# Mask bias formed on ScalarE as Relu of the scaled adjacency, with scores scaled by 2^-90

## What was changed

The query matrix M is scaled by 2^-90 where it is split into parts, so the scores come out scaled by 2^-90. ScalarE writes the bias as Relu(1 - 2^126 adj), which is 1 where adj is 0 and 0 elsewhere. VectorE's masking becomes (score - bias) x 2^90. The bias instruction leaves VectorE's program, where it stood after the masking of a step, for ScalarE's, where it stands after the exponential and ahead of the copies of turned and bounced chunks; its two waits go with it.

```diff
+SMALL = 2.0 ** -90
+STEEP = 2.0 ** 126
...
-                    copy(M[:, :, HI, :], mP).then_inc(m_hi, 1)
+                    nc.scalar.activation(M[:, :, HI, :], mP, ACT.Copy, scale=SMALL).then_inc(m_hi, 1)
...
-                    low(M[:, :, LO, :], mP, M[:, :, HI, :]).then_inc(m_lo, 1)
+                    nc.vector.scalar_tensor_tensor(out=M[:, :, LO, :], in0=mP, scalar=SMALL,
+                                                   in1=M[:, :, HI, :].bitcast(F32), op0=ALU.mult,
+                                                   op1=ALU.subtract).then_inc(m_lo, 1)
...
@@ ScalarE, step @@
                     exponential(a)
+                if live(k, s, -1):
+                    mask_bias(k, s, 1)
                 if of_pe(s, 9) and live(k, s, 9):
                     e = nth_turn(k, s, 9)
                     act.wait_ge(turn_done, e + 1)
...
+            def mask_bias(k, s, ahead):
+
+                t, a = BODY * k + s + ahead, (s + ahead) % BODY
+                if not is_static(k) or t >= 2:
+                    act.wait_ge(masked, t - 1)
+                act.wait_ge(adj_ready, t + 1)
+                nc.scalar.activation(bias[:, a % 2, :], adj[:, a, :], ACT.Relu, bias=one[:, :], scale=-STEEP)\
+                    .then_inc(bias_ready, 1)
...
@@ VectorE @@
-            def mask_bias(k, s, ahead):
-
-                t, a = BODY * k + s + ahead, (s + ahead) % BODY
-                if not is_static(k) or t >= 2:
-                    dve.wait_ge(masked, t - 1)
-                dve.wait_ge(adj_ready, t + 1)
-                nc.vector.tensor_scalar(bias[:, a % 2, :], adj[:, a, :], 0.0, -BIG, ALU.is_le, ALU.mult)\
-                    .then_inc(bias_ready, 1)
...
-                                                   scale=1.0, scalar=-2.0 * BIG, op0=ALU.add, op1=ALU.max,
+                                                   scale=1.0 / SMALL, scalar=-2.0 * BIG, op0=ALU.subtract, op1=ALU.max,
                                                    accum_out=mx[:, u, c:c + 1]).then_inc(masked, 1)
...
-                if live(k, s, -1):
-                    mask_bias(k, s, 1)
...
-            mask_bias(0, 0, 0)
+            nc.vector.memset(one[:, :], 1.0).then_inc(one_ready, 1)
             walk(dve, step)
```

More of the change, by code:

```diff
@@ L785, in attention @@
         veps, rstd = sb("veps_att", [P, 2, 1], F32), sb("rstd_att", [P, 2, 1], F32)
+        one = sb("one", [P, 1], F32)
         scoreP = [ps(f"scoreP{i}") for i in range(4)]
@@ L796, in attention @@
         q_done, q_hi, q_lo = sem("q_done"), sem("q_hi"), sem("q_lo")
-        adj_ready, bias_ready = sem("adj_ready"), sem("bias_ready")
+        one_ready, adj_ready, bias_ready = sem("one_ready"), sem("adj_ready"), sem("bias_ready")
         scores_done, masked, mrow_ready, nmax_ready = (sem(n) for n in
@@ L1113, in late @@
                     late_high(i)
+            act.wait_ge(one_ready, 1)
+            mask_bias(0, 0, 0)
             walk(act, step)
```

## What the kernel has to compute

```python
def gnn(x, adj, W1, W2):
    layer = lambda x, W: relu(concatenate([x, adj @ x], axis=1) @ W)
    return layer(layer(x, W1), W2)

def attention(x, S, W, U):
    S = S + eye(n)
    h = x @ W
    scores = h @ U @ h.T
    mask = S > 0
    att = softmax(where(mask, scores, -inf), axis=-1) * mask
    return (S * att) @ h

x = layernorm(x + gnn(x, adj, W1, W2))
x = layernorm(x + attention(x, adj, W, U))
```

## Baseline

| | before |
|---|---|
| median of 3 runs | 1668.41 us (1665.42 to 1668.83) |
| profiled execution, its own time | 1664.41 us |
| its span in the trace | 1662.2 us |
| TensorE matmul busy | 1613.3 us, 97% |
| VectorE busy | 1150.7 us, 69% |
| ScalarE busy | 744.2 us, 45% |
| GpSimd busy | 628.0 us, 38% |
| granted TensorE clock | 0.999 |

### One profiled run, no edit

How to read it: one execution, slowest core, us unless ns; L and a number is a source line. 1 busy time by engine, 2 the same in 40 slices (tenths; PEclk the granted TensorE clock), 3 DMA queues, 4 the chain that set the end, 5 groups by cost and what they waited for, 6 DMA issues and landing times. The chain is left out here.

```text
span 1662.2 us, 28448 instructions
## 1 busy us (share of the span) xinstructions
PE 1613.3 (97%) x8040; PEld 1347.7 (81%) x8040; DVE 1150.7 (69%) x2483; ACT 744.2 (45%) x1439; POOL 628.0 (38%) x541
## 2 busy tenths in 40 slices
PE   8999999999999999999989999999999999999997
PEld 6888888888888888888878788887777887888875
DVE  5555454555466656666577898788898888888885
ACT  5554444454444444444324444444444444444443
POOL 0000000000000000000038787787777787787784
PEclk9999999999999999999999999999999999999999
DMA  7655555555556565656857767776767767777762
GB/s 290 218 200 188 185 191 180 192 200 190 200 188 221 211 213 177 223 211 215 304 197 225 224 211 227 230 227 216 221 204 219 225 212 221 216 223 225 231 194 67
DMA packets 217839, 349.57 MB, mean 210 GB/s; under 512 B 24000, under 2 KB 135616, under 8 KB 216896
## 3 DMA queue, kind: packets, MB, share of 16 engines
q1 hardware_dynamic: 211024, 333.28, 61.6%
q10 hardware_dynamic: 6768, 15.73, 2.5%
HBM read 280.23 MB, written 68.68 MB: 210 GB/s over the span
## 5 line engine op out<-in xcount | busy, mean ns | idle before, releaser
L436 DVE TENSOR_TENSOR adj_parts<-adj_raw,adj_parts 128x512 fp32r<-128x512 f32 x512 | 350.0, 691 | 316.2 <-ACT adj_parts L297 315.4
L297 ACT ACTIVATE adj_parts<-adj_raw 128x512 fp32r<-128x512 f32 x512 | 320.8, 631 | 393.8 <-PE aggP L574 390.6
L985 POOL TENSOR_TENSOR pm<-pm,adj 128x512 f32<-128x512 f32 x252 | 341.5, 1356 | 129.4 <-ACT pm L1070 129.4
L1296 PE MATMUL accP<-node_x,weight_parts 128*128 128x512 f32 x1008 | 372.0, 406 | 17.1 <-DVE weight_parts L1122 13.7
L285 POOL TENSOR_TENSOR rstd<-veps,neg_half 128x1 f32<-128x1 f32 x32 | 18.0, 563 | 816.8 <-DVE veps L524 816.8
L1298 PE MATMUL accP<-node_x,weight_parts 128*128 128x256 f32 x1008 | 282.7, 280 | 0.0
L990 POOL TENSOR_TENSOR weight_parts<-flip_raw,weight_parts 128x512 fp32r<-128x512 f32 x186 | 246.6, 1326 | 29.2 <-ACT weight_parts L1076 26.1
L1070 ACT ACTIVATE pm<-pm,nmax 128x512 f32<-128x512 f32 x256 | 182.3, 712 | 148.2 <-DVE nmax L1182 148.2
L1296 PEld LDWEIGHTS accP<-node_x,weight_parts 128*128 128x128 f32 x1008 | 189.4, 188 | 72.0 <-DVE weight_parts L1122 14.6
L1136 DVE TENSOR_SCALAR bias<-adj 128x512 bf16<-128x512 f32 x256 | 239.8, 937 | 4.2 <-POOLq L980 4.2
L1173 DVE CUSTOM_DVE_ANT_0 pm<-scoreP,bias 128x512 f32<-128x512 f32 x256 | 175.9, 687 | 79.6 <-PE scoreP L1281 53.0
(11 more groups left out here) (177 smaller groups left out, 2188.3 us busy)
## 6 DMA issues: line engine op xcount, KB each, us to landing
adj_raw<-adjT SPq DMA_DIRECT2D x256, 512.0 KB, 3.4
adj<-adjN SPq DMA_DIRECT2D x128, 512.0 KB, 4.0
zd<-adj SPq DMA_DIRECT2D x186, 256.0 KB, 3.1
flip_raw<-zd SPq DMA_DIRECT2D x744, 64.0 KB, 2.1
x1T<-src_parts ACTq DMA_DIRECT2D x7, 1024.0 KB, 8.3
node_h<-x1T SPq DMA_DIRECT2D x14, 512.0 KB, 6.0
src_raw<-xT SPq DMA_DIRECT2D x8, 512.0 KB, 4.8
h1T<-outT ACTq DMA_DIRECT2D x8, 512.0 KB, 3.4
```

Source lines behind the costliest of these rows:

```text
L297: return nc.scalar.activation(out, value, ACT.Copy)
L436: return nc.vector.tensor_tensor(out, value, high.bitcast(F32), ALU.subtract)
L985: return nc.gpsimd.tensor_tensor(pm[:, slot(a), :], pm[:, slot(a), :], adj[:, a, :], ALU.mult)
L1296: nc.tensor.matmul(acc[:, :], parts[:, HI, at], H[:, j, :, :].rearrange("p h n -> p (h n)"), start=j == 0, stop=False)
```

## Forecast, written ahead of the run

TensorE was taken to bound the attention stage, so a lighter VectorE buys only TensorE's waits. Terms 14.4 + 7 - 4 gave 17 us less, taken as 15: 1653 us, with 1641 to 1672 us in 8 cases of 10.

## Measured

Change in run time: +1.6%.

| | before | after |
|---|---|---|
| median | 1668.62 us (1665.42 to 1669.42, 4 runs) | 1694.36 us (1692.80 to 1696.71, 4 runs) |
| ratio to before | | 1.0159, 95% interval 1.0141 to 1.0178 |
| span of the profiled execution | 1662.2 us | 1690.9 us |
| TensorE matmul busy | 1613.3 us | 1625.4 us |
| VectorE busy | 1150.7 us | 950.0 us |

What follows compares the result with a forecast made beforehand.

Steps and rivals of the forecast that it cites:

- A lighter VectorE gives back the waits: Attention stage, TensorE's waits: nearly all of 14.4 us for weighting and about half of 13.7 us for low part go.
- ScalarE has room for the passes: ScalarE, attention stage: 256 added passes at about 630 ns, some 161 us, fit its idle time.
- The series at the turned chunks costs about 4 us: Turned chunks: masking, bias, copy, low part in series end 0.15 us later, roughly 4 us over half of 62 chunks.
- The other side: Turned chunks: copy delayed 0.5 us or more at each of 62, costing TensorE 31 us; about 1685 us; slower 0.20.

## Afterwards

### Why the prediction was wrong

I predicted 1653 us, 15 us faster; measured were 1694.4 us against 1668.6, 25.7 us slower, outside my range of 1641 to 1672 us.

**Main cause.** ScalarE's new pass stands ahead of its copies of the turned or bounced chunk, and begins with a wait for VectorE's masking. ScalarE stood still there for 192.8 us, and the copies behind the pass in its program came late for VectorE, GpSimd and in the end TensorE, though their data was mostly there: at the turned chunks the copy started 1.56 us after the turn on average, against 0.12 us before. With the pass and its waits moved behind the copies, and nothing else changed, the kernel took 1635.1 us: the order of the two blocks alone is worth 59.3 us, and it turns a gain of 32 us into a loss of 26.

**"A lighter VectorE gives back the waits": right, but undersized.** I counted only two waits of TensorE's matmuls, 28.1 us, and took 21 of them. With the bias left out on both engines the kernel took 1629.0 us, 38 us less than before. Those two waits fell to 2.4 us, and they were not all: the weight loads' idle time ahead of the turns, for which the profile names no cause, fell from 15.6 to 3.1 us too.

**"ScalarE has room for the passes": right.** I reckoned 161 us from copies of 630 ns; they took 719 ns each, 183.9 us. With all passes done but not bound to the masking, the kernel took 1629.2 us, as with none. The Trainium skill, "ScalarE: Activation LUTs", section "Table sets: the hidden batching unit", says that Relu is in every table set, so that it needs no switch beside Exp; the traces agree, with one table load of 1.3 us before and after.

**"The series at the turned chunks costs about 4 us": the step that failed.** The series itself (masking, bias, copy, low part) was right, and so nearly was its length: I estimated 2.8 us from the end of the turn to the end of the low part, and it took 2.86 us on average. What I compared it with was wrong. I read 2.65 us before from one chunk, took it for the half of the chunks with little wait, and so got 0.15 us more. That half, the second turned chunk of each tile, took 2.25 us on average before (2.01 us in the median) and 2.91 us after, so 0.66 us more. Moreover, a lighter VectorE would have shortened this path if the pass had not joined it: with the pass behind the copies it took 1.86 us over all turned chunks, 1.00 us less than with the pass ahead. With the pass ahead of the copy only in the two of eight steps that copy a turned chunk, the kernel took 1666.4 us, 31.3 us more than with it behind all copies, not 4. I had also expected half of the matmuls' 13.7 us of waits for the low part to go; they fell only to 9.6 us, and the weight loads' wait for it, which I had not counted, rose from 14.3 to 31.7 us.

**What I left out, and put at nothing without a reason.** The six steps of eight that copy a bounced chunk. Before the change ScalarE's copies waited 143.9 us for their DMA. I took this idle time as room for the passes, and did not ask whether the new wait would outlast it. It did: ScalarE reached the copy after the data (5.3 us of waits for the DMA were left), GpSimd waited 97.8 us for it against 22.7, and so the weighting, which stands behind in GpSimd's program, came late for TensorE's turn. With the pass ahead of these copies only, the kernel took 1656.3 us, 21.2 us more than with it behind all copies, and TensorE waited 23.6 us for the weighting.

**The other side.** My strongest way to a slower kernel was that the copy in series with masking and bias is late at every turned chunk, 1685 us, at a chance of 0.20. It named the turned chunks' share of the cause, and its 31 us, a guess of 0.5 us at each of 62 chunks, is close to the 31.3 us measured for them alone. That 1685 us also came within 10 us of the measured time is luck: it counted 14.4 us of gain where 38 us were to be had, and left out the bounced chunks.

**How wait and pass combine.** Against 1629.0 us with neither, the waits alone cost 30.7 us (ScalarE then only signals, and masking reads zeros), the passes alone 0.3 us, and both together 65.4 us. A pass without a wait fills idle time. A pass behind a wait lengthens the path from the masking to the copies; that this is how the other 34 us arise fits the path from the turn to the low part (2.45 us on average with the waits alone, 2.86 us with both) and TensorE's small waits for the low part with the waits alone (2.2 us against 8.9 us over the same stretch), but was not measured by itself.

**What is open.** The exponential behind the pass was not separated: with the pass last in the step it costs at most the 6 us by which that kernel lies above the one with no bias. Nor was the part of the 59.3 us assigned, 6.8 us, that neither kind of step shows alone. More bias buffers, which might keep the order and shorten the wait, were not tried.

### What to carry to other kernels

When work moves to another engine, its waits move too: ask what stands behind them in that engine's program order, and whether those instructions' inputs will be ready first. Put what waits for a slow partner behind what is already ready in the step; here that was worth 3.5% of the time with no work changed. Idle time of the new engine is room for work, and not for a wait: price the two apart, and count the path from the wait's release through the new work to every consumer, at each kind of step.

### What the runs showed of the hardware

The comparison that left VectorE took 937 ns on average, but single ones took from 0.42 to 1.57 us. Timeline of the kernel before:

```profile
1214.00 1.29 POOL L985 TENSOR_TENSOR pm<-pm,adj 128x512 f32<-128x512 f32 x1
...
1214.16 1.42 DVE L1136 TENSOR_SCALAR bias<-adj 128x512 bf16<-128x512 f32 x1
...
1216.53 0.42 DVE L1136 TENSOR_SCALAR bias<-adj 128x512 bf16<-128x512 f32 x1
...
1216.80 1.30 POOL L985 TENSOR_TENSOR pm<-pm,adj 128x512 f32<-128x512 f32 x1 [1.51 <-ACT pm L1070]
```

While GpSimd multiplies, the comparison takes 1.42 us and ends 0.29 us after GpSimd does (1215.29 to 1215.58); with GpSimd idle it takes 0.42 us. The whole timeline bears the two rows out: the 57 comparisons with no GpSimd instruction beside them took 0.42 or 0.43 us, and the 174 that started while one was running took 1.18 us on average. So more than half of the 239.8 us was waiting for GpSimd: at 0.42 us each the 256 would take 108 us. The Trainium skill, "SBUF — State Buffer", section "SBUF: two separate sides", describes the port pair that GpSimd shares with VectorE's two-port instructions as an exclusive lock, where the one that comes second blocks until the other is done; these two rows agree. GpSimd gained too: its weighting fell from 1356 to 1299 ns on average, and before the change its large instructions that started during a comparison took 1.46 us on average, those with none beside them 1.29 us. On ScalarE the pass took 0.72 us in the median, both where GpSimd was busy beside it and where it was idle.
